# One scan of 512 columns in place of two of 256, with batched first values, and six of sixteen output products on GpSimd

**Profiler page.** How to read it: one execution, slowest core, us unless ns; L and a number is a source line. 1 busy time by engine, 2 the same in 40 slices (tenths; PEclk the granted TensorE clock), 3 DMA queues, 4 the chain that set the end, 5 groups by cost and what they waited for, 6 DMA issues and landing times.

```text
span 4440.2 us, 61475 instructions; the slowest of 8 cores (4355.9 to 4440.2 us)
## 1 busy us (share of the span) xinstructions
PE 2318.9 (52%) x11415; PEld 1407.4 (32%) x11415; DVE 3292.1 (74%) x5260; ACT 2420.3 (55%) x5545; POOL 2989.4 (67%) x2457
## 2 busy tenths in 40 slices
PE   0034443434444353444444577677676766639683
PEld 0023332323223232323323344344343432214341
DVE  0028788889898888989888888878888888826225
ACT  0027677776767777676777555555555554412122
POOL 1027788888788888878888777777777777701442
PEclk9766766667676666767667788888888877869896
DMA  8975544534343434423232213223232120052865
GB/s 110 120 175 110 157 105 114 125 99 138 86 138 101 124 114 107 132 63 110 77 98 101 89 64 124 64 70 120 59 105 83 66 75 20 4 177 60 303 233 193
DMA packets 145137, 490.19 MB, mean 110 GB/s; under 512 B 21136, under 2 KB 70288, under 8 KB 119979
## 3 DMA queue, kind: packets, MB, share of 16 engines
q1 hardware_dynamic: 129547, 371.64, 26.7%
q0 software_dynamic: 15200, 114.53, 13.6%
HBM read 538.05 MB, written 104.95 MB: 145 GB/s over the span
## 4 chain that ended last, share of the span: by engine, by line
DVE 25%; issue 24%; PE 19%; ACT 17%; another core or an unknown queue 6%; DMA 4%; POOL 2%; DVEq 1%; ACTq 1%; SPq 0%; POOLq 0%
DVE PP L660 20%; PE PP L494 7%; ACT PP L594 5%; ACT carryb L600 4%; PE PP L1272 3%; PE PP L453 2%; ACT L594 2%; PE PP L481 2%; PE PP L499 1%; DMA accb<-Ws_f 1%; PE PP L464 1%; PE PP L865 1%; PE PP L899 1%; DMA wdt1b<-Wd_bf 1%
## 5 line engine op out<-in xcount | busy, mean ns | idle before, releaser
L660 DVE TENSOR_TENSOR_SCAN PP<-PP,carryb,dBu2b 128x256 f32<-128x256 f32 x864 | 596.3, 735 | 242.6 <-ACT carryb L600 235.7
L660 DVE TENSOR_TENSOR_SCAN PP<-PP,carryb,dBu0b 128x256 f32<-128x256 f32 x944 | 651.7, 735 | 47.6 <-ACT carryb L600 26.5
L660 DVE TENSOR_TENSOR_SCAN PP<-PP,carryb,dBu1b 128x256 f32<-128x256 f32 x944 | 651.5, 734 | 41.4 <-ACT carryb L600 37.3
L660 DVE TENSOR_TENSOR_SCAN PP<-PP,carryb,dBu3b 128x256 f32<-128x256 f32 x944 | 651.0, 734 | 20.4 <-ACT carryb L600 11.3
L464 PE MATMUL PP<-xirawb,wcv0b 128*128 128x256 bf16 x512 | 107.3, 380 | 686.7 <-ACT xirawb L530 562.9
L318 POOL TENSOR_TENSOR dBu0b<-du0b,bcl0b 128x512 f32<-128x512 f32 x64 | 80.9, 1264 | 335.9 <-DMA bcl0b<-bc_hbm 282.9
L464 PEld LDWEIGHTS PP<-xirawb,wcv0b 128*128 128x128 bf16 x512 | 63.1, 130 | 738.5 <-issue 718.0
L600 ACT ACTIVATE carryb<-PP 128x2 f32<-128x2 f32 x1848 | 286.1, 155 | 1.9 <-DVE PP L660 1.9
L464 PE MATMUL PP<-xirawb,wcv1b 128*128 128x256 bf16 x512 | 102.8, 369 | 281.4 <-ACT xirawb L530 234.5
L644 DVE TENSOR_TENSOR du0b<-d0b,u0b 128x512 f32<-128x512 f32 x3 | 2.7, 900 | 283.0 <-ACT d0b L564 283.0
L594 ACT ACTIVATE PP<-d0b,negAb 128x512 f32<-128x512 f32 x208 | 143.4, 691 | 125.2 <-DVE PP L660 114.3
(11 more groups left out here) (509 smaller groups left out, 8235.5 us busy)
## 6 DMA issues: line engine op xcount, KB each, us to landing
wdt0b<-Wd_bf SPq DMA_DIRECT2D x64, 1024.0 KB, 5.2
wdt1b<-Wd_bf SPq DMA_DIRECT2D x64, 1024.0 KB, 5.3
Wr_bf<-Wr_f POOLq DMA_DIRECT2D x32, 1024.0 KB, 9.4
wx0b<-Wi_bf SPq DMA_DIRECT2D x56, 512.0 KB, 4.2
wx1b<-Wi_bf SPq DMA_DIRECT2D x56, 512.0 KB, 3.7
wx2b<-Wi_bf SPq DMA_DIRECT2D x56, 512.0 KB, 4.4
wcv0b<-cv_bf SPq DMA_DIRECT2D x64, 256.0 KB, 2.8
wcv1b<-cv_bf SPq DMA_DIRECT2D x64, 256.0 KB, 2.7
```

What stands on the lines that cost most here:

```text
L660: sc = ve.tensor_tensor_scan(out=h[:, c * TA:(c + 1) * TA], data0=decay[i % 2][:, c * TA:(c + 1) * TA], data1=dBu[i % RB][:, c * TA:(c + 1 ...
```

**Old kernel.**

| what | value |
|---|---|
| time, median of 3 runs | 4445.12 us (4438.29 to 4487.84) |
| the profiled execution | 4441.77 us |
| its span on core 1, the slowest | 4440.2 us |
| spans of the odd cores 1, 3, 5, 7 | 4440.2, 4429.7, 4435.4, 4439.2 us |
| spans of the even cores 0, 2, 4, 6 | 4355.9, 4392.6, 4386.0, 4397.0 us |
| VectorE busy on core 1 | 3292.1 us (74%) |
| GpSimd busy on core 1 | 2989.4 us (67%) |
| ScalarE busy on core 1 | 2420.3 us (55%) |
| TensorE busy on core 1 | 2318.9 us (52%) |
| scan (line 660), one of 256 columns | 734 to 735 ns |
| share of the chain that ended last: VectorE, ScalarE, TensorE | 25%, 17%, 19% |

**Reference program.**

```python
A = -jnp.exp(A_log)                      # 16 states
def step(h, inp):                        # one token
    u_i, d_i, B_i, C_i = inp
    dA = jnp.exp(d_i[:, None, :] * A[None, :, None])
    h = h * dA + d_i[:, None, :] * B_i[:, :, None] * u_i[:, None, :]
    y_i = jnp.sum(h * C_i[:, :, None], axis=1)
    return (h, y_i)
_, ys = lax.scan(step, h0, xs)
y = (ys + xi * D_param) * silu(res)
return y @ W_out
```

**Modification.** The two scans of a unit become one scan of 512 columns. The decay at the first column of either tile is set to zero once, so that the scan restarts there, and the first column of `dBu` then has to hold the first state itself. These first states are made on VectorE for the 16 units of a channel pair at once (`make_first`), from decays at the first column (`e0`, two small ScalarE activations for each pair), `carry`, and B at the first token, which goes through a small DRAM tensor (`b0_hbm`) and is spread over the partitions by a transfer. ScalarE copies two of these values into each unit's `dBu` (`put_first`). GpSimd and ScalarE write only the other 255 columns of each tile. Also, 6 states of 16 instead of 5 have their product h*C on GpSimd, and the buffers of h go by an explicit plan.

```diff
-POOL_N = (2, 5, 8, 11, 14)
+POOL_N = (1, 4, 6, 9, 12, 14)
...
+        for i in range(self.n):
+            b = i % 5 if i < self.r0 else 3 + self.cp[i] % 2 if i % NST in POOL_N else self.cd[i] % 3
+            self.hslot.append(b)
+            self.hprev.append(held.get(b))
+            held[b] = i
...
-                ge.tensor_tensor(half(dBu[i % RB][:]), half(du[q % 2][:]),
-                                 bcl[n][:, 0:TA].rearrange("p (o t) -> p o t", o=1).broadcast_to([128, 2, TA]),
+                ge.tensor_tensor(rest(dBu[i % RB][:]), rest(du[q % 2][:]),
+                                 bcl[n][:, 1:TA].rearrange("p (o t) -> p o t", o=1).broadcast_to([128, 2, TA - 1]),
                                  ALU.mult).then_inc(s_dbu, 1)
...
+            def load_b0(k):
+                sy.wait_ge(s_bcw, 32 * (k + 1))
+                if k >= 2:
+                    sy.wait_ge(s_first, 8 * (k - 1))
+                sy.dma_start(out=b0[k % 2][:],
+                             in_=b0_hbm[k:k + 1, :].broadcast_to([128, NST])).then_inc(s_b0[k % 2], 16)
...
                     se.activation(out=d_b[q % RD][:], in_=d_b[q % RD][:], func=AF.Ln,
-                                  bias=1.0).then_inc(s_d, 1)
+                                  bias=1.0).then_inc(s_ln, 1)
+                    se.wait_ge(s_ln, SLOT[key] + 1)
+                    for c in range(2):
+                        ins = se.activation(out=pairs(e0[:, (q % RD) * 32:(q % RD + 1) * 32])[:, :, c],
+                                            in_=negA[:], func=AF.Exp,
+                                            scale=d_b[q % RD][:, c * TA:c * TA + 1])
+                    ins.then_inc(s_d, 1)
...
-                se.activation(out=decay[i % 2], in_=d_b[q % RD][:], func=AF.Exp,
+                se.activation(out=rest(decay[i % 2]), in_=rest(d_b[q % RD][:]), func=AF.Exp,
                               scale=negA[:, n:n + 1]).then_inc(s_dA, 1)
+
+            def put_first(i):
+                q, n = i // NST, i % NST
+                if n == 0:
+                    se.wait_ge(s_first, q + 1)
+                if i >= RB:
+                    se.wait_ge(s_scan, i - RB + 1)
+                se.activation(out=half(dBu[i % RB][:])[:, :, 0:1],
+                              in_=first[q % 2][:, 2 * n:2 * n + 2].rearrange("p (c o) -> p c o", o=1),
+                              func=AF.Copy).then_inc(s_put, 1)
...
                 if i >= 0 and i + 1 < NN:
                     make_decay(i + 1)
+                if i >= 0 and i + 2 < NN:
+                    put_first(i + 2)
                 if i >= 1:
                     keep_carry(i - 1)
...
+            def make_first(q):
+                k = q // 8
+                ve.wait_ge(s_b0[k % 2], 16 * (k // 2 + 1))
+                if q >= 8:
+                    ve.wait_ge(s_keep, NST * (q - 7))
+                if q >= 2:
+                    ve.wait_ge(s_put, NST * (q - 1))
+                ve.tensor_tensor(fpart[:, 0:32], e0[:, (q % RD) * 32:(q % RD + 1) * 32],
+                                 carry[:, (q % 8) * 32:(q % 8 + 1) * 32], ALU.mult).then_inc(s_fp, 1)
+                ve.wait_ge(s_du, q + 1)
+                ve.tensor_tensor(pairs(fpart[:, 32:64]),
+                                 b0[k % 2][:].rearrange("p (n o) -> p n o", o=1).broadcast_to([128, NST, 2]),
+                                 half(du[q % 2][:])[:, :, 0].rearrange("p (o c) -> p o c", o=1).broadcast_to([128, NST, 2]),
+                                 ALU.mult).then_inc(s_fp, 1)
+                ve.wait_ge(s_fp, 2 * q + 2)
+                ve.tensor_tensor(first[q % 2][:], fpart[:, 0:32], fpart[:, 32:64], ALU.add).then_inc(s_first, 1)
+
             def scan(i):
                 ve.wait_ge(s_dbu, i + 1)
                 ve.wait_ge(s_dA, i + 1)
...
+                ve.wait_ge(s_put, i + 1)
+                p = pl.hprev[i]
+                if p is not None:
+                    ve.wait_ge(s_keep, p + 1)
+                    if p >= R0:
+                        ym_wait(ve, p)
+                ve.tensor_tensor_scan(out=h_at(i), data0=decay[i % 2], data1=dBu[i % RB][:], initial=0.0,
+                                      op0=ALU.mult, op1=ALU.add).then_inc(s_scan, 1)
...
                 if n == 12 and i + 4 < NN:
                     make_du(q + 1)
+                if n == 13 and i + 3 < NN:
+                    make_first(q + 1)
```

More of the change, by code:

```diff
@@ L100, in __init__ @@
         self.nd, self.np = d, q
+        self.hslot, self.hprev, held = [], [], {}
+        for i in range(self.n):
[3 more added lines that the diff above has]
+            held[b] = i
 def build_nc():
@@ L134, in build_nc @@
     g_sp = dm("g_sp", [SPLIT, 128, CT * TA], BF16, spk)
+    b0_hbm = dm("b0_hbm", [NCH, NST], F32, spk)
     bc_hbm = dm("bc_hbm", [NCH, 32, TA], F32, spk)
@@ L176, in build_nc @@
     s_keep = S("s_keep")
+    s_ln = S("s_ln")
+    s_first = S("s_first")
+    s_fp = S("s_fp")
+    s_put = S("s_put")
+    s_b0 = [S(f"s_b0{i}") for i in range(2)]
     s_dbu = S("s_dbu")
@@ L264, in program @@
         bcl = [sf(f"bcl{i}", [128, UW], F32) for i in range(NST)]
+        b0 = [sf(f"b0{i}", [128, NST], F32) for i in range(2)]
+        e0 = sf("e0", [128, RD * 2 * NST], F32)
+        fpart = sf("fpart", [128, 4 * NST], F32)
+        first = [sf(f"first{i}", [128, 2 * NST], F32) for i in range(2)]
         bcst = [sf(f"bcst{i}", [32, TA], F32) for i in range(2)]
@@ L273, in program @@
         half = lambda ap: ap.rearrange("p (c t) -> p c t", t=TA)
+        rest = lambda ap: half(ap)[:, :, 1:TA]
+        pairs = lambda ap: ap.rearrange("p (n c) -> p n c", c=2)
         decay = pb[0:2]
@@ L279, in h_at @@
         def h_at(i):
-            if i >= R0 and i % NST in POOL_N:
-                return hS[pl.cp[i] % 2][:]
-            return hP[i % 3]
+            b = pl.hslot[i]
+            return hP[b] if b < 3 else hS[b - 3][:]
         def ym_wait(e, i):
@@ L398, in store_bc @@
                 sy.dma_start(out=bc_hbm[k], in_=bcst[k % 2][:]).then_inc(s_bcw, 16)
+                sy.dma_start(out=b0_hbm[k:k + 1, :].rearrange("o n -> n o"),
+                             in_=bcst[k % 2][0:NST, 0:1]).then_inc(s_bcw, 16)
+            def load_b0(k):
[4 more added lines that the diff above has]
+                             in_=b0_hbm[k:k + 1, :].broadcast_to([128, NST])).then_inc(s_b0[k % 2], 16)
             def load_bc(k, n):
-                sy.wait_ge(s_bcw, 16 * (k + 1))
+                sy.wait_ge(s_bcw, 32 * (k + 1))
                 i = (k - 1) * NU + 7 * NST + n
@@ L429, in sp_front @@
                 act[k * NU + 71].append((store_bc, k))
+                act[k * NU + 73].append((load_b0, k))
                 if k + 2 < NK:
@@ L546, in evac @@
                     if k >= 2:
-                        se.wait_ge(s_bcw, 16 * (k - 1))
+                        se.wait_ge(s_bcw, 32 * (k - 1))
                     se.activation(out=bcst[k % 2][:], in_=b[0:32, 0:TA], func=AF.Copy).then_inc(s_ev, 1)
@@ L607, in act_front @@
                     make_decay(0)
+                    put_first(0)
+                    put_first(1)
                 if i >= 0 and i + 1 < NN:
                     make_decay(i + 1)
+                if i >= 0 and i + 2 < NN:
+                    put_first(i + 2)
                 if i >= 1:
@@ L630, in dve_front @@
             ve.memset(xr3[:, :, 0:3], 0.0).then_inc(s_halo, 1)
+            for b in range(2):
+                ve.memset(half(decay[b])[:, :, 0:1], 0.0)
             ve.memset(carry[:], 0.0).then_inc(s_init, 1)
@@ L684, in dve_front @@
             make_du(0)
+            make_first(0)
             for i in range(NN):
```

**Effect.** Slower: a run takes 1.9% more time than it did.

The kernel with the change takes 4535.24 us (median of 10 runs) where the kernel before takes 4446.5 us: a ratio of 1.0191, 95% interval 1.0144 to 1.0237. It is slower by about 1.9%. In some executions the cores of a die ran at a lower clock and the time was up to about 1% longer: medians and ratios still hold some of these, in the experiments more on the side of before, while the profiled executions and the stage times do not. The profiled execution of after took 4527.2 us (before: 4441.77 us); its odd cores span 4518.5 to 4525.6 us, its even cores 4355.4 to 4363.6 us.

What follows compares the result with a forecast made beforehand. VectorE was taken to bound both stages of the odd cores, the slowest; some 50 us gained in the prefix and some 50 us in the suffix gave 4445 - 100 = 4345 us, with a range of 4240 to 4445 us.

Steps and rivals of the forecast that it cites:

- the price of the three operations: On VectorE, three dependent operations of 32 columns, once in 16 units: about 0.19 us each, 0.05 us per unit.
- The gain of the scan: On VectorE, one scan of 512 columns costs an estimated 1.18 us in place of two at 0.64: 0.10 us less per unit.
- two steps per column: In VectorE's scan, each column takes two steps of about 1.09 ns, so 0.56 us of 0.64 is columns.
- The way to the other side that was named: VectorE's scan of 512 columns costs 1.28 us, GpSimd has no slack: about 4,490 us; chance of slower by over 1% 0.12.
- The waits on ScalarE: VectorE's waits on ScalarE's bursts remain; the small activations lengthen the bursts by perhaps 0.02 us per unit.
- a gain of 0.08 us per unit: In the suffix, with one product of 16 leaving VectorE (0.04 us per unit), 640 units gain some 50 us.
- On an even core, which was to gain more: The even cores, with 1,408 units with products, gain more than the odd ones and stay below them; no size given.

**Why the prediction was wrong.**

**The main cause.** The change was forecast at 4345 us and took 4535 us. The first states of a channel pair are made by a batch of three VectorE operations of 32 columns that each read two SBUF tensors, and in these traces such an operation does not finish before the GpSimd operation during which it starts: all 39 products e0*carry in 1,000 us of the prefix ended 0.05 us after GpSimd's. The batch took 1.89 us per pair in the prefix and 2.73 us in the suffix. With the batch left out the kernel took 4293 us. With the same arithmetic done in four operations that read at most one SBUF tensor each, the profiled execution took 4402 us, 125 us less than with the change as it was and 40 us less than the kernel before.

**The step that failed** is the price of the three operations, "about 0.19 us each", 0.05 us per unit. It came from a row of the stages behind the last chunk, where GpSimd is busy 139 of 540 us; in the prefix it is busy 503 of 600 us. The batch cost 0.12 us per unit in the prefix and 0.17 us in the suffix. No rival in the prediction named this. A row for it stood in the kernel before: its d*u (one VectorE operation of 512 columns for each pair, from two SBUF tensors, which GpSimd multiplies by B) ended at least 0.55 us after the GpSimd operation that it met in all 41 cases between 1000 and 2000 us, and took up to 1.28 us where a product of 512 columns with h in PSUM takes 0.66. One of them, which ends 0.55 us after GpSimd's operation:

```profile
1806.95 1.26 POOL L318 TENSOR_TENSOR dBu3b<-du0b,bcl15b 128x512 f32<-128x512 f32 x1
...
1807.76 1.00 DVE L644 TENSOR_TENSOR du1b<-d1b,u1b 128x512 f32<-128x512 f32 x1
```

**The sum.** For each unit of the prefix the forecast was a gain of 0.03 us: 0.10 from the scan, less 0.05 for the batch and 0.02 for ScalarE. What came was a loss of 0.07 us: 0.15 gained by the scan, against 0.12 for the batch, 0.04 for d*u and 0.07 for the waits (each rounded). By this sum the last two are also what kept the kernel with the operands in PSUM, at 4402 us, 57 us above the forecast.

**The gain of the scan was right in direction, and larger.** A saving of 0.10 us per unit was forecast from two steps per column (0.56 us of columns in 0.64 us leave only 0.08, so the forecast's own split gave a little less); 0.15 us came (20.74 to 18.27 us per pair of 16 units). The Trainium skill, page "DVE: opcode table, instruction layouts, handler registers and perf-mode slots", section "Datapath and trigger behaviour", says that the scan runs at half throughput; the trace comes near that, with 1.21 us for a scan of 512 columns, 1.8 times the 0.66 us of a product of 512. The way to the other side that was named, a scan that is all columns, fell: 512 columns start every 1.13 us, not 1.28.

**d*u was left out.** It costs 1.36 us per pair in place of 0.75 in the prefix: on average it now starts with 0.71 us of GpSimd's operation still to go, where it was 0.27 us, and 5 of 39 were held through a second GpSimd operation, where none of 41 was. Why it now starts earlier in GpSimd's operation is not shown; without any first states it is no cheaper (68.9 us busy for 44 of them).

**The waits on ScalarE were named but mis-sized.** Some 0.02 us per unit were allowed for longer bursts; the waits grew by 1.11 us per pair, 0.07 us per unit. About a third of that stands already in the kernel without any first states, where ScalarE does none of the added work: there the scans, which cover less of a burst, are the likely reason. The rest goes with ScalarE's small activations. Leaving out the two behind each softplus gave back 43 us of the time and again about a third of the waits; the last third is left to the copies of the first states into `dBu`, by difference.

**In the suffix** a gain of 0.08 us per unit was forecast and 0.03 us came (20.4 us over 640 units). The scan gained there too, 2.8 us per pair, and the products on VectorE 2.0; the batch and longer waits took most of it. On an even core, which was to gain more, the stage with products gained only 12 us. The sixth product and the new order of the h buffers were not run by themselves.

**What to carry to other kernels.**

Before a short VectorE operation is priced, look where its operands lie and what GpSimd does meanwhile. Here, beside a GpSimd engine that was busy 503 of 600 us, an operation of 32 columns with two SBUF tensors cost what was left of GpSimd's operation, up to 1.3 us. Take the price from a row in the same company, not from a quiet stage. Where such an operation can't be moved, try it with one tensor in PSUM: here the same product then took 0.196 us, and a value per partition from SBUF beside one SBUF and one PSUM tensor did not bring the hold back (0.228 us).

**What was not expected of the hardware.**

An operation of 32 columns took 0.19 us alone and up to 1.3 us behind GpSimd, while GpSimd's own operations kept their 1.26 us. A scan of 512 columns starts 1.13 us after the one before it, less than two scans of 256 (1.28 us), with a duration of 1.19 to 1.23 us, so that consecutive scans overlap by almost 0.1 us.
